# Sharing the bias tiles of a four-layer graph kernel between GpSimd and VectorE, and adding the identity block by block

## What was changed

GpSimd makes the tiles 0 to 7 and VectorE the tiles 8, 9 and 10, in one buffer of their own (the head of `slot_k`), at three places: tile 8 before layer 0's additions, tile 9 after the addition of product 5 and tile 10 after that of product 7. Each waits until the one before it is stored. The identity's eleven additions move from before layer 1's first projection results are split into the loop over the first logits, one at the head of each turn, and the sums' inverses move behind that loop. TensorE now waits for the diagonal block that it is about to read, and no longer for all of them ahead of the logits.

```diff
+        bias_here = slot_k[:, 0:N]
...
+        POOL_BIAS = 8
...
-            store_bias(range(5, T))
+            def store_bias_dve(t):
+                sp.wait_ge(s_bias_dve, 2 * (t - POOL_BIAS) + 2)
+                sp.dma_start(bias_dram[t * P:t * P + ROWS[t], :], bias_here[0:ROWS[t], :]).then_inc(s_bias_dve_out, 16)
+
+            store_bias_dve(8)
+            store_bias(range(5, 7))
+            store_bias_dve(9)
+            store_bias(range(7, POOL_BIAS))
+            store_bias_dve(10)
...
-            for t in range(T):
+            for t in range(POOL_BIAS):
...
             def first_group(k):
 
+                pe.wait_ge(s_s_ready, k + 1)
                 last = first_product(bank(6), 0, 0, k)
...
             project_qk(0, hT)
-            pe.wait_ge(s_s_ready, 1)
             logits(0, first_group)
...
+            act.wait_ge(s_bias_dve_out, 16 * (T - POOL_BIAS))
             take_qk(0)
...
+            def bias_tile(t):
+
+                r = ROWS[t]
+                n = t - POOL_BIAS
+                if n:
+                    dve.wait_ge(s_bias_dve_out, 16 * n)
+                nc.vector.tensor_scalar(bias_here[0:r, :], rows_b[0:r, t, :], 0.0, MASKED / 2,
+                                        ALU.is_equal, ALU.mult).then_inc(s_bias_dve, 1)
+                dve.wait_ge(s_bias_dve, 2 * n + 1)
+                nc.vector.tensor_tensor(bias_here[0:r, :], bias_here[0:r, :], rows_b[0:r, t, :],
+                                        ALU.add).then_inc(s_bias_dve, 1)
+
+            dve.wait_ge(s_adj_in[2], 32)
+            bias_tile(8)
             dve.wait_ge(s_sup_taken, T)
...
+                if t in (5, 7):
+                    bias_tile(9 + (t - 5) // 2)
...
-            dve.wait_ge(s_sums, 2 * T)
-            dve.wait_ge(s_adjT_out, 16 * 6)
-            for sums in (row_sum, col_sum):
-                last = nc.vector.tensor_scalar(sums, sums, 1.0, 1e-12, ALU.add, ALU.max)
-            link(last)
-            nc.vector.reciprocal(row_inv, row_sum)
-            nc.vector.reciprocal(col_inv, col_sum).then_inc(s_inv, 1)
-            for k in range(T):
+
+            def add_self(k):
+
                 r = ROWS[k]
                 dst = adjT[0:r, k, k * P:k * P + r]
-                last = nc.vector.tensor_tensor(dst, dst, ident[0:r, 0:r], ALU.add)
-            last.then_inc(s_s_ready, 1)
+                nc.vector.tensor_tensor(dst, dst, ident[0:r, 0:r], ALU.add).then_inc(s_s_ready, 1)
...
-            def tops(s):
+            def tops(s, beside):
                 for t in range(T):
+                    beside(t)
...
             take_low(0)
-            tops(0)
+            dve.wait_ge(s_adjT_out, 16 * 6)
+            tops(0, add_self)
+            inverse_sums()
```

More of the change, by code:

```diff
@@ L265, in graph_layers @@
         s_hole, s_bias, s_bias_out = sem("hole"), sem("bias"), [sem("bias_out0"), sem("bias_out1")]
+        s_bias_dve, s_bias_dve_out = sem("bias_dve"), sem("bias_dve_out")
         s_hproj, s_hproj_dve, s_hproj_act = sem("head_proj"), sem("head_proj_lo"), sem("head_proj_hi")
@@ L381, in _ @@
                 store_adjT(b)
-            store_bias(range(5, T))
+            def store_bias_dve(t):
[6 more added lines that the diff above has]
+            store_bias_dve(10)
             for i in range(2):
-                sp.wait_ge(s_bias_out[i], 16 * ((T + 1 - i) // 2))
+                sp.wait_ge(s_bias_out[i], 16 * ((POOL_BIAS + 1 - i) // 2))
+            sp.wait_ge(s_bias_dve_out, 16 * (T - POOL_BIAS))
             for u, src in ((u1, U1), (u2, U2), (u3, U3)):
@@ L476, in _ @@
             last.then_inc(s_ones, 1)
-            for t in range(T):
+            for t in range(POOL_BIAS):
                 r = ROWS[t]
                 ring = bias_ring[t % 2]
-                pool.wait_ge(s_adj_in[min(t // 4, 2)], 16 if t < 8 else 32)
+                pool.wait_ge(s_adj_in[t // 4], 16)
                 if t >= 2:
@@ L921, in exps @@
                     act.wait_ge(s_top, T * s + t + 1)
-                    if s == 0:
+                    if s == 0 and t < POOL_BIAS:
                         act.wait_ge(s_bias, t + 1)
+                    elif s == 0:
+                        act.wait_ge(s_bias_dve, 2 * (t - POOL_BIAS) + 2)
                     b0 = 3 * (t % 2) * BANK
@@ L1264, in _, with inverse_sums @@
                         norm_coef(NORM_1[b], QUAD_TILES[b])
+                if t in (5, 7):
+                    bias_tile(9 + (t - 5) // 2)
             take_hT(1)
-            dve.wait_ge(s_sums, 2 * T)
-            dve.wait_ge(s_adjT_out, 16 * 6)
-            for sums in (row_sum, col_sum):
-                last = nc.vector.tensor_scalar(sums, sums, 1.0, 1e-12, ALU.add, ALU.max)
-            link(last)
-            nc.vector.reciprocal(row_inv, row_sum)
-            nc.vector.reciprocal(col_inv, col_sum).then_inc(s_inv, 1)
-            for k in range(T):
+            def add_self(k):
                 r = ROWS[k]
                 dst = adjT[0:r, k, k * P:k * P + r]
-                last = nc.vector.tensor_tensor(dst, dst, ident[0:r, 0:r], ALU.add)
-            last.then_inc(s_s_ready, 1)
+                nc.vector.tensor_tensor(dst, dst, ident[0:r, 0:r], ALU.add).then_inc(s_s_ready, 1)
+            def inverse_sums():
+                dve.wait_ge(s_sums, 2 * T)
+                for sums in (row_sum, col_sum):
+                    last = nc.vector.tensor_scalar(sums, sums, 1.0, 1e-12, ALU.add, ALU.max)
+                link(last)
+                nc.vector.reciprocal(row_inv, row_sum)
+                nc.vector.reciprocal(col_inv, col_sum).then_inc(s_inv, 1)
             def split_low(u):
@@ L1549, in _ @@
             take_low(1)
-            tops(1)
+            tops(1, lambda t: None)
             attention(1, search(1))
```

## The computation

```python
h = relu(layernorm(x))                       # layer 0
support = h @ weight
x = x + (1 - t) * support + t * (adj @ support)

h = relu(layernorm(x))                       # layer 1
S = adj + eye(N)
Rf = S / S.sum(axis=1, keepdims=True)
Rb = S / S.sum(axis=0)[:, None]
for s in range(2):
    A = softmax(top_p(softmax((Xa @ W1) @ W2 @ (Xa @ W3).T)))
    Xf = Rf @ Xf;  Xb = Rb @ Xb;  Xa = A @ Xa
    Z = Z + Xf @ U1[s] + Xb @ U2[s] + Xa @ U3[s]

# layer 2, eight heads
a = q @ k.T * scale + adj + adj
a = where(adj == 0, -1e6, a)
```

## Where the time went without the edit

| | before |
|---|---|
| median of 3 runs | 1798.81 us (1797.68 to 1799.24) |
| the profiled execution's own time | 1797.73 us |
| its span | 1795.9 us |
| TensorE busy | 1508.1 us (84%) |
| VectorE busy | 1152.7 us (64%) |
| ScalarE busy | 835.1 us (47%) |
| GpSimd busy | 165.4 us (9%) |

### Profiler output for the unedited kernel

How to read it: one execution, slowest core, us unless ns; L and a number is a source line. 1 busy time by engine, 2 the same in 40 slices (tenths; PEclk the granted TensorE clock), 3 DMA queues, 4 the chain that set the end, 5 groups by cost and what they waited for, 6 DMA issues and landing times.

```text
span 1795.9 us, 25017 instructions
## 1 busy us (share of the span) xinstructions
PE 1508.1 (84%) x10173; PEld 1162.9 (65%) x10173; DVE 1152.7 (64%) x1963; ACT 835.1 (47%) x1253; POOL 165.4 (9%) x133
## 2 busy tenths in 40 slices
PE   5988696999940028669999999999999999998998
PEld 5843385864830027566877868778796877866887
DVE  4677988415999989866556465655646556465571
ACT  4737651736888036544344443444434344444220
POOL 5960011010100003300000000000000000000001
PEclk9999898999975559889999999999999999999999
DMA  8530000000041000204526154351524525197000
GB/s 301 199 106 1 0 1 1 1 0 1 1 174 67 0 1 25 76 1 87 92 40 113 28 106 73 71 107 27 107 47 87 92 41 111 28 198 159 0 7 25
DMA packets 269380, 116.71 MB, mean 65 GB/s; under 512 B 248614, under 2 KB 260376, under 8 KB 268500
## 3 DMA queue, kind: packets, MB, share of 16 engines
q1 hardware_dynamic: 269268, 115.14, 28.1%
HBM read 36.39 MB, written 17.44 MB: 30 GB/s over the span
## 4 chain that ended last, share of the span: by engine, by line
PE 62%; DVE 17%; ACT 10%; issue 7%; DMA 3%; SPq 0%; DVEq 0%; POOL 0%; POOLq 0%; ACTq 0%
PE psum L726 26%; PE psum L792 16%; PE psum L541 9%; ACT psum L946 6%; PE psum L547 4%; PE psum L641 3%; DVE slot_p L1369 2%; DVE small L1372 2%; DVE slot_u L1475 2%; PE psum L616 2%; DMA slot_b<-in_adj 2%; DVE slot_b L1490 1%; PE psum L601 1%; DVE slot_p L1418 1%; DVE slot_k L1477 1%
## 5 line engine op out<-in xcount | busy, mean ns | idle before, releaser
L792 PE MATMUL psum<-slot_h,slot_p 128*128 128x256 f16 (+2 forms) x2904 | 330.7, 272 | 1.6 <-DMA slot_p<-slot_r 1.0
L726 PE MATMUL psum<-slot_k,slot_v 128*128 128x512 f16 (+2 forms) x1584 | 318.0, 355 | 12.7 <-DVE slot_b L1605 6.9
L792 PEld LDWEIGHTS psum<-slot_h,slot_p 128*128 128x128 f16 (+2 forms) x2904 | 286.0, 99 | 36.6 <-DVE slot_x L1614 1.9
L726 PEld LDWEIGHTS psum<-slot_k,slot_v 128*128 128x128 f16 (+1 forms) x1584 | 156.8, 99 | 156.3 <-DVE slot_b L1605 8.2
L1139 ACT ACTIVATE psum<-psum,small 128x1354 f32<-128x1354 f32 (+1 forms) x88 | 119.9, 1362 | 271.5 <-DVE small L1590 271.5
L1331 DVE SCALAR_TENSOR_TENSOR slot_p<-slot_b,small 128x1354 f32<-128x1354 f32 x126 | 201.1, 1660 | 2.7 <-DVE small L1316 2.7
L946 ACT ACTIVATE psum<-slot_b,small 128x1354 f32<-128x1354 f32 (+1 forms) x122 | 168.0, 1377 | 37.9 <-DVEq L1326 37.9
L726 PE MATMUL psum<-slot_t,slot_b 128*128 128x170 f16 x2304 | 176.1, 238 | 2.5 <-DVE slot_t L1557 2.5
L726 PEld LDWEIGHTS psum<-slot_t,slot_b 128*128 128x128 f16 x2304 | 173.5, 98 | 3.2 <-DVE slot_t L1557 2.8
L1586 DVE CUSTOM_DVE_ANT_0 psum<-psum,slot_a 128x1354 f32<-128x1354 f32 (+1 forms) x88 | 138.2, 1571 | 37.1 <-PE psum L726 37.1
L661 PE MATMUL psum<-ident,small 128*1 128x128 f32 x4 | 1.2, 394 | 136.7 <-DVE small L1427 126.9
(11 more groups left out here) (228 smaller groups left out, 2511.7 us busy)
## 6 DMA issues: line engine op xcount, KB each, us to landing
bias<-slot_u SPq DMA_DIRECT2D x10, 677.0 KB, 3.9
slot_a<-bias SPq DMA_DIRECT2D x1, 6770.0 KB
slot_b<-adj_transposed SPq DMA_DIRECT2D x10, 677.0 KB, 5.0
slot_b<-in_adj SPq DMA_DIRECT2D x2, 2708.0 KB, 15.6
adj_transposed<-slot_a SPq DMA_DIRECT2D x2, 2560.0 KB
slot_w<-in_L_gnn_Wout SPq DMA_DIRECT2D x8, 256.0 KB, 3.2
adj_transposed<-slot_a SPq DMA_DIRECT2D x1, 1650.0 KB
slot_u<-in_L_gnn_U SPq DMA_DIRECT2D x6, 256.0 KB, 4.6
```

What stands on the lines that cost most here:

```text
L726: last = nc.tensor.matmul(dst, lhs(pl), rhs(pr), start=(first and n == 0 and m == 0), stop=(final and n == len(pieces) - 1 and m == len(PA ...
L792: last = nc.tensor.matmul(dst, pT2[n % 2][0:ROWS[k], part, k, 0:ROWS[i]], vw[0:ROWS[k], other, k, :], start=(part == HI and k == 0 and oth ...
```

## A guess before measuring

TensorE's products set the pace until 103.6 us, then the last norm's serial chain through VectorE. About 3.6 us from the norm plus 1 us from the clock gave 4.6 us saved, so 1794.2 us, range 1791.5 to 1797.0.

## Measured

New time over old: 0.9961, so close to no change.

Measured side by side, five runs each, the kernel takes 1790.73 us (1789.54 to 1791.98) after the change and 1797.68 us (1796.88 to 1799.24) before it. The ratio is 0.9961, with a 95% interval of 0.9950 to 0.9971: 7 us faster. The profiled execution after took 1790.77 us.

The account below looks back on a forecast made before the run.

Parts of the forecast that it names:

- the identity's move: Identity's additions and inverses, moved from beside TensorE's projections into gaps of the first logits: neither save nor cost much.
- The norm's term: Norm of the last three tiles: two small VectorE operations fall from 2.13 and 2.63 to 0.6 us each, saving about 3.6 us.
- The clock's term: TensorE after the last norm: a shorter wait may keep its clock at 2.4 GHz for part of 6.8 us, credited 1 us.
- The rival on the slow side: VectorE's third tile ends 8 us after the last product, delaying the norm: about 1802 us; chance of slower 0.05.

## Afterwards

### Why the prediction was right in its direction and too small in its size

The main cause of the 7 us is what the prediction named: VectorE was held behind GpSimd's bias operations in the norm of layer 0's last three tiles. A tensor_scalar and a scalar_tensor_tensor on 128x3 elements took 2.13 and 2.63 us before and 0.17 and 0.16 us after. That shortens the passage by 4.5 us, and TensorE's clock, which no longer falls after the shorter pause, gives another 2.1 us in the profiled execution. That the overlap with the norm is the cause is shown by the kernel in which GpSimd still makes all eleven tiles but the last one only after that norm: it took 1790.28 us, 0.9964 of before, as much as the change itself (0.9961). What each half of the change is worth was measured too: with the bias tiles alone shared out the kernel took 1791.08 us, with the identity's additions alone moved 1797.62 us, where before stood at 1797.05 us. So, within intervals of some 2 us, the whole gain belongs to the bias tiles; that the identity's move neither saves nor costs was forecast and held.

The Trainium skill, in "SBUF — State Buffer", section "Who interferes with whom", says that VectorE and GpSimd share a pair of SBUF ports as an exclusive lock, that a VectorE operation with two SBUF inputs contends with a GpSimd operation that reads SBUF, and that one in a two-port mode waits for the whole of a GpSimd operation that was issued first. The trace of before agrees: the held operations ended within 0.05 us of GpSimd's, while a reciprocal (0.18 us) and a copy out of PSUM (0.64 us each) beside GpSimd's operations were not held.

The time came out at 1790.73 us, below the range of 1791.5 to 1797.0 and 3.5 us under the forecast of 1794.2. The mechanism was right; two terms of the sum were too small, and the time that it was taken off was too high. Together they make 3.1 of the 3.5 us.

- The norm's term was mis-sized. The prediction said that the small operations would be held for 0.6 us each by the beta additions that now run beside them (eleven additions of 128x256 that GpSimd does after its bias work), so that the norm gains 3.6 us. The price came from two other small operations, on 128x11, which took 0.50 and 0.77 us beside these additions before. The two of the norm took 0.17 and 0.16 us and the norm gained 4.5 us. The beta additions start with the norm, one every 0.68 us, and the two operations start 1.35 and 2.00 us after the first of them, close to where one addition gives way to the next (1.36 and 2.04). That this timing spared them is argued, not shown. With the bias tiles alone shared out the two fell at the same places and took 0.17 and 0.16 us again, and two later operations on 128x11 beside the same additions took 1.44 us together.
- The clock's term was mis-sized. The prediction credited 1 us for the granted clock (the share of full speed that the chip allows TensorE; 1.00 is 2.4 GHz); in the profiled executions it was 2.1 us: 0.58 on the six transposes and what follows them to the projections, 1.50 on the projections (10.83 to 9.33 us). The row of 100 to 120 us with its mean of 0.83 was read as 6.8 us at 1.2 GHz, part of it idle; but by stretches of 5 us the clock before was 1.00 from 100 to 110 us, then 0.57 and 0.75. If it was low in one piece, that piece reached from about 110.7 to 117.5 us, an estimate from these two rows, and the transposes and the projections filled 4.4 of those 6.8 us; half of that, 2.2 us, was to be had. With the pause of before filled by matmuls, and the norm as slow as before, the kernel took 1794.81 us, ratio 0.9983 (0.9974 to 0.9992), with a granted clock of 1.00 and projections of 9.32 us: that is the clock's share by itself. The share is not sure in every execution, since with the bias tiles alone shared out the profiled run's clock averaged 0.70 from 110 to 115 us, in the projections, which took 11.02 us.
- The starting point was 1.1 us high. The forecast gain of 4.6 us was taken off the median of 1798.81 us from three runs; in the comparison, which has those three runs and two more, the kernel before took 1797.68 us. Those three runs alone reached from 1797.68 to 1799.24 us, so a range whose lower end was 7.3 us under that median, with an expected gain of 4.6, left too little room for both terms to be larger.

The two rows of stretches of the kernel before from which the clock's term is worked out, with the granted clock as the third figure from the end:

```profile
110.00:115.00 5.00, 1.86 (x7) 1.55 (x8) 3.64 (x7) 2.99 (x6) 5.00 (x8) 0.57 0.09 32
115.00:120.00 5.00, 5.00 (x10) 2.15 (x9) 4.97 (x14) 0.88 (x2) 3.53 (x5) 0.75 0.14 51
```

The rival on the slow side, that VectorE's third tile would end after the last product, was far off: it ended at 93.1 us, while the last product ended at 103.5 us.

In total the first logits start 6.55 us earlier: 4.5 by the norm and 2.1 by the clock. The remaining 0.35 us to the difference of the spans is within what executions of one kernel differ by; its cause is open.

### What to carry to other kernels

- A VectorE operation on a handful of elements that takes microseconds, as the 2.13 and 2.63 us here, can be a wait in disguise: compare its end with the ends of GpSimd's operations. Before sharing the work out, see whether GpSimd's last operation can simply be put behind the short serial passage; here that one wait gave as much as three tiles on VectorE.
- When a serial passage with TensorE idle becomes shorter, count its following matmuls at both clock levels, from rows, and not only the wait itself; here that was 2.1 of the 7 us.

### What the runs showed of the hardware

- GpSimd set VectorE's pace here without any semaphore between the two: before the change the norm of the last three tiles ended when GpSimd's last bias operation did (110.84 and 110.81 us), and in the kernel with the identity alone moved, where the last product came 0.9 us earlier, it ended at 110.60, again with GpSimd's (110.59).
- The granted clock fell in one profiled execution (0.70 from 110 to 115 us) and stayed at 1.00 in another whose pauses on TensorE were alike, some 2 us; projections took 11.02 and 9.33 us.
